# Waiting for the gathers of a tile in four groups on GpSimd

## The chip, the cores and the metric

The kernel runs on one core of one Trainium2 chip. The metric is the device time of the whole kernel in microseconds; each version is timed in several runs and the median is given. One more execution is recorded by the hardware profiler; the rows below come from that one.

## The reference

Two layers on a batch of 8 images of 56 x 56 positions with 128 channels, all in float32. The first is a deformable convolution followed by a small MLP; the second is causal attention and a layer of 8 experts of which each token takes two. What matters here is the deformable part:

```python
xp = x @ w_in + b_in
h = gelu(batch_norm(depthwise_conv3x3(x)))
offset = h @ w_off + b_off            # 4 groups x 9 points x (x, y)
mask = softmax(h @ w_msk + b_msk)     # over the 9 points
y = dcn_core(xp, offset, mask) @ w_out + b_out
x = x + gamma1 * layer_norm(y)
x = x + gamma2 * layer_norm(mlp(x))
```

`dcn_core` samples, for each output position, group and point, the image of that group (32 channels) at a shifted place by bilinear interpolation: four corners, each weighted, times the mask, and sums over the nine points. The places depend on the data, so the corners must be gathered.

## The kernel before

The 25,088 positions are cut into 196 tiles of 128 positions. A position needs 36 samples (4 groups x 9 points). Two of them (`DENSE = 2`) are worked out in another way, with matmuls; the other 34 (`FETCHED`) are gathered from a table in HBM, `column_table`, that holds at each place the values of a column of two positions, so that one index brings 4 corners of 32 channels (512 bytes) to a partition.

For each tile GpSimd (POOL) issues 34 indirect DMAs (line 723), one for each sample, each with 128 indices and 64 KB. They write into `ring`, which has 4 slots (`RING`), one for a tile; all 34 of a tile add 16 to the semaphore `gathered[r]` of its slot when they land. Before a tile POOL waits until the tile's indices have been loaded (`iw_in`, line 720, and the event of line 721). The loop over tiles is a hardware loop of 49 iterations in three ranges (line 739), with four tiles unrolled in it.

A tile is handed to VectorE (DVE) by the semaphore `tile_ready`. In the kernel before, POOL waits for the landing of tile t behind the sixth gather (e = 5) of tile t + 1 (lines 728 and 733) and then raises `tile_ready` (line 734). The first such event tells of no tile, so DVE waits for t + 2 (line 1075). The last tile has a wait and an event behind the loop (lines 741 and 742).

DVE multiplies a tile's corners by their weights (line 1080), sums them (lines 1092 and 1096) and then raises `ring_free` (line 1101). SyncE waits for that before it loads the indices and weights of the tile four later into the slot (`ring_load`, lines 620 and 622), for which POOL's wait on line 720 stands. The rest of the work (the front of the convolution for images ahead, the dense samples, the MLP of the tiles that are done, attention and experts of the image pair before) is interleaved with the tiles in one order that is written out by hand (`timeline`, line 439) and that all engines but POOL follow. POOL has nothing to do but the gathers once its constants have been loaded.

The places in the code that the change and the prediction touch: `fill_ring` (line 717), the loop and the final event (lines 737 to 742), and `multiply` (line 1070).

Of the kernel before, what the change touches and what calls it, by code (L numbers as in the profile page):

```python
# [34 lines left out]
PRIMED = 16  # L35
RING = 4
# [12 lines left out]
MAGIC = 1597463007.0  # L49
DENSE = 2  # L50
FETCHED = GP - DENSE
DY = 4
VALID = DY - 1
NB = (POS + 2 * VALID - 1) // (2 * VALID)
STRIPES = (POS + VALID - 1) // VALID
APART = 2.5
ROWS_KEPT = 2 + DY
STAGES = NB // 2
# [29 lines left out]
def per_parity(j):  # L88

    return (NJ + 1) // 2 if j % 2 == 0 else NJ // 2  # L90


def build(nc, x, w, consts, out):
    N = x.shape[0]
    NTOK = N * TOK
    TILES = NTOK // 128
# [14 lines left out]
    def sb(name, shape, dt=F32):  # L111
        return ctx.enter_context(nc.sbuf_tensor(name, shape, dt))

    def sem(name):
        return ctx.enter_context(nc.semaphore(name))

    with ctx:
# [41 lines left out]
        w_out4 = sb("w_out4", [128, C])  # L159
        stripes = sb("stripes", [2 * PAD, NB, DY * CG])  # L160
        drow = sb("drow", [TT, LEAD, DENSE, NT, ROWS_KEPT])
# [7 lines left out]

        ring = sb("ring", [128, RING, FETCHED * CORNERS, CG])  # L170
        x0 = ring[0:TT].rearrange("p r e c -> p (r e c)")[:, 0:NJ * NT * C]\
# [57 lines left out]

        wts_p = bank[WTS_BANK][:, 0:FETCHED * CORNERS]  # L230
        zeros = kT[0:PAD, 0, 0:2 * C]
# [6 lines left out]
        iw_out = [sem(f"iw_out{i}") for i in range(2)]  # L238
        iw_in = sem("iw_in")
        passed = sem("passed")  # L240
        table_zeroed = sem("table_zeroed")
        x0_in = [sem(f"x0_in{j}") for j in range(NJ)]
        ident_in = sem("ident_in")
# [5 lines left out]
        gathered = [sem(f"gathered{i}") for i in range(RING)]  # L249
# [26 lines left out]
        tile_ready = sem("tile_ready")  # L276
# [82 lines left out]
        def zero_borders(eng, n, count):  # L359

            for y0, below in ((0, 0), (POS - 1, 1)):
                eng.dma_start(table_v[n, y0, :, 1:1 + IMG, below].rearrange("g x d -> x g d"),
                              zeros[0:IMG, 0:G * CG].rearrange("p (g d) -> p g d", g=G)).then_inc(count, 16)
            for x_ in (0, PAD - 1):
                eng.dma_start(table_v[n, :, :, x_].rearrange("y g b d -> y g (b d)"),
                              zeros[0:POS, :].rearrange("p (g d) -> p g d", g=G)).then_inc(count, 16)
# [314 lines left out]
        @block.gpsimd  # L681
        def _(pool):
            def const(dst, src):
                pool.dma_start(dst, src).then_inc(cst_in, 16)
                NCONST[0] += 1

            pool.memset(zeros, 0.0).then_inc(zeroed, 1)
            pool.wait_ge(zeroed, 1)
            pool.dma_start(gidx[:, :], consts["gidx"]).then_inc(gathered[RING - 1], 16)
            zero_borders(pool, 0, border_out)  # L690
            with nc.allow_non_contiguous_dma("constants"):
                const(w_out[:, :], w["w_out"])
                const(w_fc1[:, :], w["w_fc1"])
                const(w_fc2[:, :, :], w["w_fc2"].rearrange("(m p) c -> p m c", p=C))
                const(b_fc1[:, :], w["b_fc1"].rearrange("(m p) -> p m", p=C))
                for k, (g_, a_, c_) in enumerate((("gamma1", "ln1_g", "ln1_b"), ("gamma2", "ln2_g", "ln2_b"))):
                    const(gamma[:, k, :], w[g_].partition_broadcast(128))
                    const(ln_a[:, k, :], w[a_].partition_broadcast(128))
                    const(ln_c[:, k, :], w[c_].partition_broadcast(128))
                const(wqT, w["WqT"])  # L700
                const(wkT, w["WkT"])
                const(wv[:, 0:C], w["Wv"])
                const(wv_row, w["Wv"][0].partition_broadcast(C))
                const(w_rt[:, :], w["router_w"])
                const(w_ex[:, :, :], w["expert_w"].rearrange("e d c -> d e c"))
                const(b_ex[:, :], w["expert_b"])
                const(causal[:, :], consts["causal"])
                const(b_rt[:, :], w["router_b"].partition_broadcast(TT))
                const(dcol[:, :], consts["dense"])
                const(w_out4[:, :], w["w_out4"])  # L710
            for n in range(1, TABLES):
                zero_borders(pool, n, table_zeroed)
            pool.wait_ge(border_out, 16 * BORDERS)
            for par in range(2):
                pool.wait_ge(table_out[par], STORES * per_parity(par))

            def fill_ring(q, source):
                for r in range(RING):

                    pool.wait_ge(iw_in, q * (RING * 32) + (r + 1) * 32)  # L720
                    pool.sem_inc(tile_begun, 1)
                    for e in range(FETCHED):
                        pool.indirect_dma_start(  # L723
                            ring[:, r, e * CORNERS:(e + 1) * CORNERS, :].rearrange("p s c -> p (s c)"), None,
                            source, bass.IndirectOffsetOnAxis(ap=idx_r[:, r, e:e + 1], axis=0),
                        ).then_inc(gathered[r], 16)
                        if e == 5:


                            if r:  # L730
                                pool.wait_ge(gathered[r - 1], q * (16 * FETCHED) + 16 * FETCHED)
                            else:
                                pool.wait_ge(gathered[RING - 1], q * (16 * FETCHED) + PRIMED)
                            pool.sem_inc(tile_ready, 1)  # L734


            ends = [(n + 1) * TOK // 128 // RING for n in range(TABLES - 1)] + [TILES // RING]
            for n in range(TABLES):
                with pool.Fori(ends[n - 1] if n else 0, ends[n]) as q:
                    fill_ring(q, table[0:(n + 1) * POS * G * PAD])  # L740
            pool.wait_ge(gathered[RING - 1], 16 * FETCHED * (TILES // RING) + PRIMED)
            pool.sem_inc(tile_ready, 1)


        @block.scalar
        def _(act):
# [37 lines left out]
            def mlp(s, n, half, last, fronts, n_att, between, then):  # L784
                k0, k1 = PARTS[half]
                cols_ = (k1 - k0) * 128
                if last or not n_att:
                    turned_tile(s * BLK + k1 - 1)
                act.wait_ge(x1_turned, FIRST + s * 2 + half + 1)
                act.activation(x1T[:, 0:cols_], bank[half][:, 0:cols_], ACT.Copy).then_inc(x1T_kept, 1)  # L790

                act.wait_ge(fc2_made, FIRST + s * 2 + half)
                for c in range(NH):
                    act.wait_ge(fc1_made, FIRST + s * (2 * NH) + half * NH + c + 1)
                    act.activation(hid[:, c, 0:cols_], bank[FC1_BANKS[c % 2]][:, 0:cols_], ACT.Gelu,
                                   bias=b_fc1[:, c:c + 1]).then_inc(hid_kept, 1)
                if between:
                    p, _, k = between
                    keep_weights(p, n, k + 1)
# [25 lines left out]
            def widen_weights(gd, d):  # L825

                act.wait_ge(d_placed, FIRST + gd * DENSE + 1)
                act.activation(t1[:, :, :].rearrange("p t (r c) -> p t r c", r=DY),
                               drow[:, gd % LEAD, d, :, 2:].unsqueeze(3).broadcast_to([TT, NT, DY, CG]), ACT.Copy)                    .then_inc(d_weights_wide, 1)

# [141 lines left out]
        def _(dve):  # L972
# [97 lines left out]
            def multiply(p, n, k):  # L1070

                t = p * PAIR_TILES + n * BLK + k
                r = t % RING

                dve.wait_ge(tile_ready, t + 2)

                dve.wait_ge(y_turned, FIRST + t - (1 if k % BLK else 0))
                dve.wait_ge(wts_kept, FIRST + t + 1)
                corners = ring[:, bass.ds(r, 1)].rearrange("p o e c -> p (o e) c")
                dve.tensor_tensor(  # L1080
                    corners, corners, wts_p.unsqueeze(2).broadcast_to([128, FETCHED * CORNERS, CG]), ALU.mult)\
                    .then_inc(weighted, 1)
# [20 lines left out]
            def tile(p, n, k):  # L1103
                multiply(p, n, k)
                sum_up(p, n, k)
# [85 lines left out]
            def attention(i, j, h, s, fronts, first, second, now, ahead):  # L1191
# [3 lines left out]
                if first:  # L1195

                    multiply(*first)
# [144 lines left out]
            def dense_rows(i, j):  # L1342
# [17 lines left out]
                step.wait()  # L1360
                for dy in range(DY):
                    step.did(dve.tensor_scalar(rows[:, :, :, 2 + dy], inside, float(dy), None, ALU.subtract))
# [108 lines left out]
        def _(pe):  # L1471
# [113 lines left out]
            def attention(i, j, h, s, fronts, first, second, now, ahead):  # L1585
                g = i * NJ + j
                u0 = units(i, j, 0)
                if now:
                    di, _, gd = dense_chunk(*now)
# [274 lines left out]
```

## Time and profile before

| | us |
|---|---|
| median of 3 runs | 8637.97 |
| lowest and highest | 8636.15, 8639.47 |
| the profiled execution | 8616.38 |
| its span, from the first to the last instruction | 8614.6 |

| engine | busy us | share of the span |
|---|---|---|
| PE (matmul) | 6140.9 | 71% |
| DVE (VectorE) | 5242.1 | 61% |
| ACT (ScalarE) | 2958.6 | 34% |
| POOL (GpSimd) | 6355.5 | 74% |

The DMA engines are busy about a quarter of the span. Waits, events and thresholds that an engine's sequencer works out are not counted as busy; they appear as POOLq, DVEq or SPq. A gather's busy time on POOL is the time in which it is issued; its data land later, and the landing shows as "DMA ring<-column_table,idx_r" where the chain of waits passes through it.

### The profile page before, as it was taken

The page shows a single profiled execution, that of the slowest core. Times are in us where ns is not written, and L with a number is a line of the kernel's source. Part 1 is how long each engine was busy: PE and PEld are TensorE (multiplying, and loading weights), DVE is VectorE, ACT ScalarE, POOL GpSimd, SP SyncE. Part 2 cuts the span into 40 slices and gives each one's busy share as a digit, 9 for nine tenths or more (in the row PEclk, how much of TensorE's full clock was granted, in tenths as well). Part 3 has the DMA queues.
Part 4 walks back from the last instruction along what each step waited for, and adds up shares of the span by engine and source line. Part 5 has one row for each costly group of instructions (what it writes and reads, how often), then busy time and mean ns, then how long its engine had stood idle before and what let it go on. Part 6 is the DMA issues. An engine that isn't in the chain of part 4 may idle for free.

```text
span 8614.6 us, 76938 instructions
## 1 busy us (share of the span) xinstructions
PE 6140.9 (71%) x22738; PEld 3480.8 (40%) x22738; DVE 5242.1 (61%) x11181; ACT 2958.6 (34%) x6012; POOL 6355.5 (74%) x6703
## 2 busy tenths in 40 slices
PE   6557686667876687667786678866878577766667
PEld 3334344334443344334443334433444344443334
DVE  5656656656565666666576657656666565565553
ACT  3323333333433243333333333423334233333322
POOL 6777777777777777777777777777777777777770
PEclk7778898888988798878888888878888787887788
DMA  4222222222222222222222222222222222222220
GB/s 107 70 65 67 73 65 70 66 69 70 65 72 66 68 71 65 72 68 66 69 72 66 70 62 75 68 68 67 65 75 67 67 66 67 60 60 62 60 60 9
DMA packets 676667, 575.36 MB, mean 67 GB/s; under 512 B 392666, under 2 KB 569026, under 8 KB 676304
## 3 DMA queue, kind: packets, MB, share of 16 engines
q0 software_dynamic: 214928, 439.68, 17.1%
q1 hardware_dynamic: 460704, 130.97, 6.8%
q8 instruction: 183, 3.00, 0.1%
q14 instruction: 180, 1.47, 0.1%
q10 hardware_dynamic: 672, 0.24, 0.0%
HBM read 500.41 MB, written 69.97 MB: 66 GB/s over the span
## 4 chain that ended last, share of the span: by engine, by line
POOL 59%; issue 21%; PE 9%; DVE 6%; DMA 4%; ACT 1%; SPq 0%; POOLq 0%; DVEq 0%; another core or an unknown queue 0%; ACTq 0%
POOL ring L723 59%; DMA ring<-column_table,idx_r 3%; PE bank L1614 2%; PE bank L1652 1%; DVE ring L1080 1%; PE bank L1638 1%; DVE y L1092 1%; PE bank L1519 1%; PE bank L1795 1%; PE bank L1774 1%; DMA wts_r<-corner_weight 0%; PE bank L1580 0%; PE bank L1691 0%; PE bank L1575 0%; ACT arena L809 0%
## 5 line engine op out<-in xcount | busy, mean ns | idle before, releaser
L723 POOL DMA_INDIRECT ring<-column_table,idx_r x6664 | 6331.4, 950 | 2058.0 <-issue 1988.2
L1080 DVE TENSOR_TENSOR ring<-ring,bank 128x4352 f32<-128x4352 f32 x196 | 918.5, 4686 | 1113.6 <-POOLq L734 1102.4
L1092 DVE TENSOR_REDUCE y<-ring 128x96 f32<-128x3456 f32 x196 | 1191.7, 6080 | 18.7 <-remote 15.5
L1519 PE MATMUL bank<-arena,stripes 116*128 116x448 f32 x2240 | 1022.9, 585 | 234.3 <-ACT arena L812 128.3
L809 ACT ACTIVATE arena<-places,dcol 116x448 f32<-116x448 f32 x1120 | 680.3, 655 | 837.8 <-DVE places L1168 830.9
L1652 PE MATMUL bank<-pT,xh 112*128 112x448 f32 (+3 forms) x1792 | 779.2, 517 | 0.8
L1638 PE MATMUL bank<-qT,kT 128*112 128x448 f32 (+3 forms) x1792 | 759.2, 509 | 6.1 <-ACT qT L867 1.2
L873 ACT ACTIVATE pT<-bank 112x448 f32<-112x448 f32 (+3 forms) x896 | 453.2, 506 | 855.4 <-PE bank L1638 611.8
L1614 PE MATMUL bank<-kT,qT 128*112 128x448 f32 (+3 forms) x1792 | 691.0, 526 | 53.0 <-ACT qT L855 35.5
L1519 PEld LDWEIGHTS bank<-arena,stripes 116*128 116x128 f32 x2240 | 416.6, 203 | 710.0 <-issue 424.0
L1240 DVE RECIPROCAL rinv<-bank 112x2 f32<-112x2 f32 x112 | 18.7, 167 | 1095.0 <-PE bank L1666 1093.6
L1219 DVE TENSOR_REDUCE cmax<-bank 112x1 f32<-112x448 f32 (+3 forms) x896 | 505.7, 579 | 252.5 <-PE bank L1614 153.8
L961 ACT ACTIVATE arena<-bank,gate 112x128 f32<-112x128 f32 x1792 | 482.7, 372 | 418.8 <-DVE gate L1413 173.0
L812 ACT ACTIVATE arena<-arena,dcol 116x896 f32<-116x896 f32 x560 | 583.4, 1042 | 18.3
L1774 PE MATMUL bank<-w_ex,xnT 128*112 128x512 f32 x896 | 563.0, 760 | 25.0 <-ACT arena L961 25.0
L1719 PE MATMUL bank<-xpad,diag 128*128 128x448 f32 x1008 | 456.4, 612 | 102.6 <-issue 55.1
L1691 PE MATMUL bank<-w_in,xflat 128*112 128x128 f32 x448 | 95.3, 381 | 578.2 <-DVE places L1168 551.3
L1614 PEld LDWEIGHTS bank<-kT,qT 128*112 128x112 f32 x1792 | 310.0, 182 | 416.4 <-issue 255.8
L1795 PE MATMUL bank<-arena,ident 112*112 112x128 f32 x3584 | 471.0, 287 | 0.0
L1638 PEld LDWEIGHTS bank<-qT,kT 128*112 128x112 f32 x1792 | 313.0, 177 | 334.9 <-issue 305.9
L1795 PEld LDWEIGHTS bank<-arena,ident 112*112 112x112 f32 x3584 | 424.3, 184 | 31.2 <-issue 3.7
L1652 PEld LDWEIGHTS bank<-pT,xh 112*128 112x128 f32 x1792 | 317.4, 192 | 270.3 <-issue 248.1
(189 smaller groups left out, 7414.5 us busy)
## 6 DMA issues: line engine op xcount, KB each, us to landing
ring<-column_table,idx_r POOLq DMA_INDIRECT x6664
column_table<-proj SPq DMA_DIRECT2D x196, 112.0 KB
corner_weight<-wts_s SPq DMA_DIRECT2D x56, 252.0 KB, 3.3
wts_r<-corner_weight SPq DMA_DIRECT2D x196, 72.0 KB
tin<-tokens SPq DMA_DIRECT2D x56, 224.0 KB, 3.1
out<-xn SPq DMA_DIRECT2D x56, 224.0 KB, 2.6
xin<-in_x SPq DMA_DIRECT2D x49, 224.0 KB, 3.9
x<-in_x SPq DMA_DIRECT2D x28, 256.0 KB, 3.2
```

Of the source, the lines that this page charges most:

```text
L723: pool.indirect_dma_start(ring[:, r, e * CORNERS:(e + 1) * CORNERS, :].rearrange("p s c -> p (s c)"), None, source, bass.IndirectOffsetOnA ...
L809: act.activation(pair[:, k * CH:(k + 1) * CH], place[d], ACT.Abs, bias=dcol[0:2 * PAD, 2 * stage + k:2 * stage + k + 1]).then_inc(d_distan ...
L812: act.activation(pair, pair, ACT.Relu, bias=dcol[0:2 * PAD, NB:NB + 1], scale=-1.0)\
L1080: dve.tensor_tensor(corners, corners, wts_p.unsqueeze(2).broadcast_to([128, FETCHED * CORNERS, CG]), ALU.mult)\
L1092: step.did(dve.tensor_reduce(y[:, k % BLK % 2, 0:(G - 1) * CG].rearrange("p (g c) -> p g c", c=CG), terms[:, 0:whole].rearrange("p (g e) c ...
L1219: dve.tensor_reduce(cmax[:, q, c:c + 1], bank[S_BANKS[m % 3]][0:TT, 0:keys(j, c, q)], AX.X, ALU.max).then_inc(s_read, 1)
L1519: pe.matmul(bank[SUM_BANKS[d]][:, 0:CH], stripes[0:rows, k, :], hats2[item % HAT_PAIRS][0:rows, k % 2 * CH:(k % 2 + 1) * CH], start=(k == ...
L1614: ins = pe.matmul(scores[0:TT, 0:n], qT[:, q * TT:(q + 1) * TT], kT[:, c, 0:n], start=True, stop=(c < j))
L1638: ins = pe.matmul(scores[0:TT, q0:CH], kT[:, c, t * TT:(t + 1) * TT], qT[:, q0:CH], start=True, stop=(c < j))
L1652: pe.matmul(bank[1][:, q0:CH], xh[:, b, :], pT[:, b % 2, q0:CH], start=(b == 0), stop=(b == blocks(j) - 1)).then_inc(px_made, 1)
L1774: pe.matmul(bank[EXPERT_BANKS[m % 3]][0:TT, :], xnT[:, m // 2 * TT:(m // 2 + 1) * TT], w_ex[:, 4 * (m % 2):4 * (m % 2) + 4, :], start=True ...
L1795: ins = pe.matmul(total, ident[0:TT, 0:TT], picked[:, t % 2, e], start=False, stop=(e == NE - 1))
```

## The change

The 34 gathers of a tile are cut into four groups that end behind the 9th, 18th, 26th and 34th. Behind each group POOL waits until all gathers of the tile so far have landed, and raises a semaphore that nothing waits for (`pool_passed`). Behind the fourth it raises `tile_ready` for this same tile. The wait behind the sixth gather and the one behind the loop are gone, and DVE waits for t + 1.

```diff
+GROUP_ENDS = (9, 18, 26, FETCHED)
...
+            def landed(r, count):
+
+                return 16 * count + (PRIMED if r == RING - 1 else 0)
+
             def fill_ring(q, source):
                 for r in range(RING):
...
                         ).then_inc(gathered[r], 16)
-                        if e == 5:
-
-
-                            if r:
-                                pool.wait_ge(gathered[r - 1], q * (16 * FETCHED) + 16 * FETCHED)
-                            else:
-                                pool.wait_ge(gathered[RING - 1], q * (16 * FETCHED) + PRIMED)
-                            pool.sem_inc(tile_ready, 1)
+                        if e + 1 in GROUP_ENDS:
+                            pool.wait_ge(gathered[r], q * (16 * FETCHED) + landed(r, e + 1))
+                            pool.sem_inc(pool_passed, 1)
+                    pool.sem_inc(tile_ready, 1)
...
-            pool.wait_ge(gathered[RING - 1], 16 * FETCHED * (TILES // RING) + PRIMED)
-            pool.sem_inc(tile_ready, 1)
...
-                dve.wait_ge(tile_ready, t + 2)
+                dve.wait_ge(tile_ready, t + 1)
```

## Rows read from the trace of the kernel before

**Rows 1.** The page: busy time of the engines; the chain that ended last, by engine.

```profile
PE 6140.9 (71%) x22738; PEld 3480.8 (40%) x22738; DVE 5242.1 (61%) x11181; ACT 2958.6 (34%) x6012; POOL 6355.5 (74%) x6703
...
POOL 59%; issue 21%; PE 9%; DVE 6%; DMA 4%; ACT 1%; SPq 0%; POOLq 0%; DVEq 0%; another core or an unknown queue 0%; ACTq 0%
```

**Rows 2.** The page's groups: busy us, mean ns of one | idle before, what ended it.

```profile
L723 POOL DMA_INDIRECT ring<-column_table,idx_r x6664 | 6331.4, 950 | 2058.0 <-issue 1988.2
```

**Rows 3.** Line 723 alone: duration ns min/median/max, first and last start; idle us, times.

```profile
L723 POOL DMA_INDIRECT ring<-column_table,idx_r x6664: 940/944/1427, 52.3 to 8413.4; - x196
...
  issue: 1988.2, 6524
...
  DMA wts_r<-corner_weight: 31.1, 13
```

**Rows 4.** Chain of waits where POOL's queue opens tile 188: start us, us, what.

```profile
8058.27 0.03 POOLq L739
8058.30 0.03 issue
8058.33 0.05 POOLq L739
8058.39 0.17 issue
8058.55 0.09 POOL ring L723
8058.64 0.05 issue
8058.69 0.02 POOLq L721
```

**Rows 5.** POOL in order of time, 8072 to 8075: start us, us, ..., [idle before].

```profile
8072.29 0.94 POOL L723 DMA_INDIRECT ring<-column_table,idx_r  x1 [0.30 <-issue]
8073.54 0.94 POOL L723 DMA_INDIRECT ring<-column_table,idx_r  x1 [0.31 <-issue]
```

**Rows 6.** Chain of waits: the multiplies of tiles 187, 192 and 195.

```profile
8074.83 0.02 issue
8074.85 4.69 DVE ring L1080
...
8313.38 4.70 DVE ring L1080
...
8461.50 4.70 DVE ring L1080
```

**Rows 7.** Chain of waits: the first and the last of 111 landings in it.

```profile
223.26 2.36 DMA ring<-column_table,idx_r
225.62 0.02 issue
225.65 0.02 POOLq L734
...
7987.05 2.46 DMA ring<-column_table,idx_r
7989.50 0.02 issue
7989.52 0.02 POOLq L734
```

**Rows 8.** A tile's last gather on POOL, and line 734 alone around its landing.

```profile
4147.78 0.94 POOL L723 DMA_INDIRECT ring<-column_table,idx_r  x1 [0.30 <-issue]
...
L734 POOLq EVENT_SEMAPHORE  x1: 17/17/17, 4153.6 to 4153.6; - x1
```

**Rows 9.** Waits of DVE: us in total, times, longest us.

```profile
DVE ring L1080 <- POOLq L734: 1102.4, 86, 24.1
```

**Rows 10.** The first gathers: lines 721 and 733 from 51 to 60, and POOL's timeline.

```profile
L721 POOLq EVENT_SEMAPHORE  x1: 17/17/17, 51.5 to 51.5; - x1
...
L733 POOLq FUSED_REGOPS  x1: 48/48/48, 54.4 to 54.4; - x1
...
52.32 1.04 POOL L723 DMA_INDIRECT ring<-column_table,idx_r  x1 [27.41 <-DMA wts_r<-corner_weight]
53.66 0.99 POOL L723 DMA_INDIRECT ring<-column_table,idx_r  x1 [0.31 <-issue]
54.96 0.94 POOL L723 DMA_INDIRECT ring<-column_table,idx_r  x1 [0.30 <-issue]
```

**Rows 11.** Chain of waits at a tile's border within an iteration of the loop.

```profile
4005.49 0.03 POOLq L720
4005.53 0.04 issue
4005.57 0.02 POOLq L721
```

More of the change, by code:

```diff
@@ L240, in build @@
         passed = sem("passed")
+        pool_passed = sem("pool_passed")
         table_zeroed = sem("table_zeroed")
```

## The prediction

> **What bounds the kernel now.** I read the page's busy shares and chain first: PE is busy 71%, DVE 61%, POOL 74%, and the chain that ended last lies 59% on POOL's gathers, with 21% "issue" [rows 1]. POOL looks a quarter idle; the groups of instructions say why it is not: 6664 gathers are busy 6331 us and nearly all idle time before them, 1988 us, is "issue" [rows 2]. The line's own view splits it: a gather takes 940 ns at the least and 944 in the median, and 6524 of them have idle time before them that nothing ended, 0.30 us each [rows 3]. The first starts at 52.3, the last at 8413.4, so (8413.4 - 52.3) / 6663 = 1.255 us a gather without one real pause, 42.66 us a tile of 34. POOL is the bound, by issuing; whatever it loses is lost.
>
> Next the old wait (L728, L733, event at L734). The chain shows POOL's queue opening tile 188 at 8058.69 (L721) [rows 4], while POOL itself began that tile's first gather at 8073.54 and tile 187's last one at 8072.29 [rows 5]: the queue stands a dozen gathers ahead of the engine. It pushes six gathers of the new tile, then stops until the old tile's last gather has landed, 8074.83, where DVE's multiply of tile 187 starts [rows 6]; POOL goes on through the six at its cadence. So today's wait costs POOL nothing, and a tile is already handed over when its last gather lands, not seven microseconds later.
>
> How late that landing is: where the chain crosses the wait it shows "DMA ring", 2.36 us from the start of the last gather the first time and 2.46 the last, 111 pieces of 2.43 in the mean, with L734 0.02 behind [rows 7]. Less the 0.94 of the gather, it lands 1.49 after its issue ends. Taking L734 against its last gather for all 195 tiles the mean is 1.65 to the event, because fourteen come 2.3 us or more after; the latest has L734 at 4153.6 for a gather that began at 4147.78, 4.9 after its end [rows 8].
>
> **The change, part by part.** *The old wait and its event at e = 5, and the last one behind the loop, go.* They cost POOL nothing, as shown, so nothing is won. DVE's count becomes t + 1 for t + 2: the dummy event of tile 0 is gone, and the event means the same landing. Its 1102 us of waits in 86 tiles [rows 9] are for POOL's pace, and grow with it.
>
> *Four waits a tile are added, each for a gather pushed just before.* Behind the waiting instruction stand the next group's gathers (and, behind the fourth, the event that DVE waits for, the wait for the tile's indices and the next tile's gathers). Nothing is left in the queue to run meanwhile: POOL finishes what it has, idles until the landing, and then must be fed again. Per wait: 1.65 us from the end of the last gather to the event, then from an event to the first gather out of an empty queue. For that the trace has one real case, the first gather: L721's event at 51.5, the gather at 52.32, 0.82 [rows 10]. It is plausible as a steady price: pushing six gathers lasted until L733 at 54.4, 2.9 / 6 = 0.48 each, and POOL's own 0.30 between gathers comes on top. The other end is 0.30, the pause between gathers that are already queued (the nearest rows of a gather starting, [rows 5]); it would need the push to cost nothing, so I take 0.82 and keep 0.30 for the range. The gap becomes 1.65 + 0.82 = 2.47 against 0.30 now: 2.17 us a wait.
>
> The landing is bounded by its own rows: 1.49 (the chain's) below, and above all waits as late as the latest, 4.9, which I take for no more than one or two in ten. The push of a group is no further cost: at 0.48 it stays ahead of the 1.25 a gather takes.
>
> The Trainium skill, "DMA: Bandwidth & Descriptors", section "Anatomy of one DMA — SWDGE (gpsimd) path", gives a DMA from GpSimd a fixed 2.0 us and its bytes at 436 GB/s, 2.15 us for 64 KB, most of it the confirmation of the last write. From a gather's start the trace measured 2.43 [rows 7]; by the page's figure every wait would be 0.28 cheaper or, with the late landings, 0.44, and the estimate 210 to 330 us lower. The trace decides; it says of both that a wait behind each group buys that confirmation 784 times in series.
>
> *Events at a tile's border.* L720's threshold and L721's event, now passed a dozen gathers ahead, come after the drain: 4005.49 to 4005.59, 0.10 [rows 11], plus one event more (tile_ready), about 0.07 by the same rows: 0.17 for three tiles in four. The fourth has the loop's end: L739 at 8058.27 to L721's end at 8058.71, 0.44 [rows 4], with the event 0.51. Thresholds of the new waits are worked out while the queue stands and cost nothing. The wait for indices (L720) has 12 gathers' worth less lead, but POOL comes 9 us a tile later; it found them landed before (of the 13 pauses put down to that load, 31.1 us, the start's is 27.4 [rows 3, 10] and the rest 0.31 each) and does so after.
>
> *How much of it counts.* The chain leaves POOL at tile 187: multiply at 8074.85, right at the landing. From there to the end, 540 us, it runs through the others; the multiply of tile 192 comes at 8313.38 and that of 195 at 8461.50, 238.5 and 386.65 behind tile 187 [rows 6], where POOL's landings are 5 x 42.66 = 213 and 341 behind. So the sum:
> - waits up to tile 187's landing: 188 x 4 - 1 = 751, x 2.17 = 1630 us;
> - borders: 141 x 0.17 + 47 x 0.51 = 48 us;
> - tail: a tile is now 42.66 + 4 x 2.17 + 0.25 = 51.6 us. Tile 192 lands 258 behind 187, 19.5 past its old multiply; tile 195 at 412.7 against 386.65 + 19.5: 6.5 more. 26 us.
>
> Together 1704. The profiled execution took 8616.38, so 10,320; the median of the timed runs stands 21.6 above the profiled one, so **10,340**. Nothing covers it: POOL had no slack; the other engines have more afterwards.
>
> **Rivals.** (a) *Cheap restart*: queued instructions start 0.30 after the event and landings are all 1.49 (with the event's 0.02): 1.51 a wait, 751 x 1.51 = 1134, borders 48, tail about 6: 9,825. For: the 0.30 is what 6,524 gathers show. Against: the one restart from an empty queue shows 0.82. (b) *Dear landings*: mid-tile groups land beside other traffic, or the restart is longer; 0.5 more a wait gives 751 x 0.5 = 376, 10,720. For: [rows 8]; against: thirteen of fourteen landings are near 1.5. With every wait as in [rows 8] it would be about 12,850; I see no reason.
> (c) *Not slower*: the standing queue itself slows the gathers (engine and queue sharing something), and after a drain they go faster. It decides at 8.9 us a tile, 0.26 a gather: the 1.255 must fall under 0.99. If the pause of 0.30 went altogether, 6664 x 0.30 = 2000 less 1704 gives about 8,340. For: nearly every period of 1.25 has a full queue behind it. Against: the first gathers out of an empty queue start 1.34 and 1.30 apart [rows 10], slower, not faster, and no gather took less than 940 ns [rows 3]. (d) *The waits don't hold POOL* (queue passes them as it does today's): 8,640. Against: today six gathers stand behind the awaited one; the change leaves none.
>
> **How the numbers follow.** Forecast 0.70 (10,100 to 10,550), (a) and what lies between 0.14, (b) 0.11, (c) 0.03, (d) 0.02. The range takes in (a) and most of (b): 9,820 to 10,700. A change under 0.2% (17 us) cannot be told from none here. Faster 0.03, same 0.02, slower 0.95.
>
> **What would show it.** In the profile after: POOL's gathers still at 944 ns, in 784 places a pause near 2.5 us before one, ended by "DMA ring"; the tile's period 51.6; POOL's busy share near 61%; DVE's wait on the event in more than 86 tiles. The pauses in mid-tile give (a) or (b) directly; a gather period under 1.2 within a group would mean (c), no pauses (d). I am wrong in mechanism if POOL's pauses are there and the time is not up by their sum.

## The result, and the profile after

The changed kernel takes 10294.2 us (median of 8 runs, 10284.4 to 10296.9) against 8635.7 for the kernel before, timed with it (8633.6 to 8639.5): a ratio of 1.1918, 95% interval 1.1905 to 1.1931. That is 1659 us slower; 1704 was forecast, and 10,340 for the time.

The page after, the same lines as [rows 1 and 2]: the span, the engines' busy time, the chain by engine, and the gathers, which are now on line 729 (busy us, mean ns of one | idle time before them and what ended most of it).

```profile
span 10289.8 us, 78015 instructions
...
PE 6214.3 (60%) x22738; PEld 3518.6 (34%) x22738; DVE 5237.1 (51%) x11181; ACT 2965.1 (29%) x6012; POOL 6364.0 (62%) x6703
...
POOL 53%; issue 25%; DMA 20%; PE 2%; DVE 1%; SPq 0%; POOLq 0%; ACT 0%; DVEq 0%; another core or an unknown queue 0%; ACTq 0%
...
L729 POOL DMA_INDIRECT ring<-column_table,idx_r x6664 | 6339.9, 951 | 3767.7 <-issue 2311.3
```

The busy time of POOL, DVE and ACT is within 9 us of what it was, PE's is 73 us and its weight loads' 38 us (1%) longer; the shares fell because the span grew. What grew is POOL's idle time before the gathers, from 2058.0 to 3767.7: 1709.7 us. And DMA, 4% of the chain before, is 20%: the landings of [rows 7], which POOL's queued gathers used to hide, now stand in the chain themselves. The line's own view answers to [rows 3]:

```profile
L729 POOL DMA_INDIRECT ring<-column_table,idx_r x6664: 941/947/1427, 52.3 to 10131.7; - x196
...
  issue: 2311.3, 6076
  DMA ring<-column_table,idx_r: 1426.7, 586
```

A gather takes 947 ns in the median for 944. The view puts 586 of the long pauses down to the landing; before the first gather of a tile other instructions of the queue stand between the landing and the gather, and such a pause is counted under "issue". From the first and last start the account closes: the gathers run 52.3 to 10131.7 instead of 52.3 to 8413.4, 1718.3 longer, of which 1709.7 are idle and 8.5 are gathers a nanosecond longer; behind the last one there are 158 us in place of 201, so the span is 1675 longer. (The profiled execution of before lay 19 below its median and that of the changed kernel 2 below, so the medians differ by 1659.)

Two pauses in the chain of waits after, one in mid-tile and one at a tile's border (start us, us, what):

```profile
4002.08 2.47 DMA ring<-column_table,idx_r
4004.55 0.02 issue
4004.57 0.02 POOLq L735
4004.59 0.73 issue
4005.32 0.95 POOL ring L729
...
4014.27 2.43 DMA ring<-column_table,idx_r
4016.70 0.02 issue
4016.72 0.02 POOLq L735
4016.74 0.06 issue
4016.80 0.02 POOLq L736
4016.82 0.06 issue
4016.88 0.03 POOLq L726
4016.91 0.04 issue
4016.96 0.02 POOLq L727
4016.98 0.73 issue
4017.71 0.95 POOL ring L729
```

The chain goes from a gather's start to its landing (2.47, where its issue takes 0.95), 0.02 to L735's event, 0.75 from there to the next gather. At the border three more instructions of the queue stand between: L736's event, the threshold of L726 and L727's event, 0.24 from L735's start to L727's. Counted over the whole trace there are 783 pauses over 0.4 us before a gather, 2.49 in the mean (2.33 in the median, one in ten over 2.89): 1.65 from the end of a gather to the event and 0.75 from the last event to the next gather, the rest at borders.

DVE's waits for a tile, the row of [rows 9]:

```profile
DVE ring L1080 <- POOLq L736: 2774.8, 141, 33.0
```

It waits in 141 tiles for 86: the longer wait is POOL's pace passed on.

### The profile page after: what moved, and what is told of

The parts are those of the page before. It is cut to its first block, busy times and chain, and to the rows that moved or that the text cites. A ratio compares the mean times of both kernels' runs of the same rounds, so it can differ in the third digit from the quotient of the medians.

```text
span 10289.8 us, 78015 instructions
## 1 busy us (share of the span) xinstructions
PE 6214.3 (60%) x22738; PEld 3518.6 (34%) x22738; DVE 5237.1 (51%) x11181; ACT 2965.1 (29%) x6012; POOL 6364.0 (62%) x6703
## 4 chain that ended last, share of the span: by engine, by line
POOL 53%; issue 25%; DMA 20%; PE 2%; DVE 1%; SPq 0%; POOLq 0%; ACT 0%; DVEq 0%; another core or an unknown queue 0%; ACTq 0%
POOL ring L729 53%; DMA ring<-column_table,idx_r 19%; PE bank L1614 0%; PE bank L1652 0%; PE bank L1638 0%; SPq L529 0%; DVE y L1092 0%; DVE ring L1080 0%; POOLq L735 0%; PE bank L1774 0%; PE bank L1795 0%; PE bank L1519 0%; POOLq L741 0%; PE bank L1580 0%; POOLq L726 0%
## 5 line engine op out<-in xcount | busy, mean ns | idle before, releaser
L729 POOL DMA_INDIRECT ring<-column_table,idx_r x6664 | 6339.9, 951 | 3767.7 <-issue 2311.3
L1519 PE MATMUL bank<-arena,stripes 116*128 116x448 f32 x2240 | 1048.3, 597 | 490.2 <-DVE part L1176 380.5
L1719 PE MATMUL bank<-xpad,diag 128*128 128x448 f32 x1008 | 479.9, 638 | 136.3 <-issue 88.9
L1691 PEld LDWEIGHTS bank<-w_in,xflat 128*112 128x112 f32 x448 | 89.1, 282 | 1137.7 <-DVE places L1168 1111.9
```

The source lines that it names most:

```text
L729: pool.indirect_dma_start(ring[:, r, e * CORNERS:(e + 1) * CORNERS, :].rearrange("p s c -> p (s c)"), None, source, bass.IndirectOffsetOnA ...
L1519: pe.matmul(bank[SUM_BANKS[d]][:, 0:CH], stripes[0:rows, k, :], hats2[item % HAT_PAIRS][0:rows, k % 2 * CH:(k % 2 + 1) * CH], start=(k == ...
```

## The experiments

The theory: POOL sends its gathers one behind the other without a break, so a wait in its queue costs exactly what the gathers queued behind the awaited one do not cover. With L from the end of a gather to the event of its landing (1.65 in the mean), 0.75 from event to gather, and n gathers of 1.256 in between, the pause is the larger of 0.30 and L + 0.75 - 1.256 n. A, the first rival: the landing grows with the gathers in flight, so that the size of the groups matters. B, the second: a wait and its event cost by themselves, whatever is queued. The kernel before took 8625.6 us beside the first four experiments and 8624.4 beside the last two; all differences of the experiments are against these. Where a fence shows a gather of an experiment, its columns are start us, us, engine, line and, in brackets, the idle time before it.

**e1_one_wait: one wait a tile.**

```diff
-GROUP_ENDS = (9, 18, 26, FETCHED)
+GROUP_ENDS = (FETCHED,)
```

> One wait a tile, behind the 34th gather, in place of four. Theory (the queue behind the wait is empty, and each wait costs its landing and a restart in series): the pause at a tile's border is the 2.65 us that the changed kernel shows there, against 0.30; 188 x 2.34 = 440, nothing in the tail (a tile is 45.0 us, tile 192 lands 225 behind tile 187 and is not waited for): about 9,075. Rival A (the landing waits for the data of all gathers in flight, so a group of 34 waits longer than one of 9): the pause is longer than 2.65 and the time above 9,150. Rival B (the cost is not in the waits one by one): anything not near a quarter of the change's 1,659 us.

Measured: 9075.1, ratio 1.0521 (1.0503 to 1.0538), 449.5 more than before. 440 more was expected: that the time itself agrees to a tenth of a microsecond is luck, since the kernel before was 10 us faster beside this run. The pauses (195) are 2.73 in the mean, 2.65 expected, and 2.57 in the median for 2.55 at the borders of the changed kernel. Behind 34 gathers the event comes 1.66 after the last one's end, where the changed kernel has 1.65. The theory's number holds, A's does not. The rival that this expectation calls B, a cost that is not in the waits one by one, fails too: a quarter of the waits costs 27% of the change's 1659. B as it is worded above also asks for a quarter, so this run does not touch it; e3 and e4 do.

**e2_every: a wait behind every gather.**

```diff
-GROUP_ENDS = (9, 18, 26, FETCHED)
+GROUP_ENDS = tuple(range(1, FETCHED + 1))
```

> A wait behind every gather, 34 a tile. Theory: each costs what one of four costs, mid-tile pauses of 2.43 us and 2.65 at the border: a tile is 34 x 0.951 + 33 x 2.43 + 2.65 = 115.2 us, 196 of them from 52.3 on and 157 us behind the last: about 22,790. Rival A (the landing grows with the gathers in flight): with one in flight the pauses are clearly shorter than 2.43, say 2.0 or less, and the time is 20,000 or less.

Measured: 22394 (one run). POOL's gathers in order of time:

```profile
4002.51 0.94 POOL L729 DMA_INDIRECT ring<-column_table,idx_r  x1 [2.23 <-DMA ring<-column_table,idx_r]
4005.66 0.94 POOL L729 DMA_INDIRECT ring<-column_table,idx_r  x1 [2.21 <-DMA ring<-column_table,idx_r]
4008.89 0.94 POOL L729 DMA_INDIRECT ring<-column_table,idx_r  x1 [2.29 <-DMA ring<-column_table,idx_r]
```

Every gather has its pause, 2.38 in the mean over 6663, where 2.43 was expected: 0.05 times 6663 is most of the 400 us that the forecast was too high. With one gather in a group the event comes 1.55 after its end in the median, 1.54 in the changed kernel and with 34 (e1); in the mean 1.58 for 1.65 and 1.66, since late landings are rarer there; why was not tried. So the landing is a delay of the last gather, not work of the group; A is gone. The rows say why large groups could not differ: a gather begins every 1.256 us and has landed some 2.5 after its start, so that hardly more than two are ever under way.

**e3_behind1 and e4_behind3: the same four waits, with gathers queued behind the awaited one.** Each group adds to a semaphore of its own, `group_in[r][k]`, and its wait stands `BEHIND` gathers later; the fourth stands in the next tile, like the wait of the kernel before. The core of the edit, against the kernel before (1 in place of 3 for e3):

```diff
+BEHIND = 3
...
-                        ).then_inc(gathered[r], 16)
-                        if e == 5:
+                        ).then_inc(group_in[r][sum(e >= x for x in GROUP_ENDS)], 16)
+                        if e == BEHIND - 1:
...
+                        if e + 1 - BEHIND in GROUP_ENDS[:3]:
+                            k = GROUP_ENDS.index(e + 1 - BEHIND)
+                            pool.wait_ge(group_in[r][k], q * (16 * GROUP_SIZES[k]) + 16 * GROUP_SIZES[k])
+                            pool.sem_inc(pool_passed, 1)
```

> The same four waits a tile for the same four groups, but each stands one gather later in the queue, so one gather is queued behind the awaited one (each group adds to a semaphore of its own). Theory: the gather that stands there covers 1.255 us of each pause: from the landings of the changed kernel and 0.75 from event to gather, 0.84 us a wait remain, 751 x 0.84 = 630: about 9,270. Rival B (a wait and its event cost by themselves, whatever is queued): near the 10,294 of the changed kernel.

Measured: 9267.9, ratio 1.0746 (1.0728 to 1.0764), 642 more than before; 630 was expected. A pause in POOL's timeline:

```profile
4005.74 0.95 POOL L727 DMA_INDIRECT ring<-column_table,idx_r  x1 [0.30 <-issue]
4007.69 0.94 POOL L727 DMA_INDIRECT ring<-column_table,idx_r  x1 [1.00 <-DMA ring<-column_table,idx_r]
4008.93 0.94 POOL L727 DMA_INDIRECT ring<-column_table,idx_r  x1 [0.30 <-issue]
```

The gather at 4005.74 is the one that stands behind the awaited one; the pause behind it is 1.00 where it was 2.3 to 2.5, and 1.16 in the mean of 783: 0.85 over the ordinary 0.30.

> The same four waits, each three gathers later in the queue. Theory: three queued gathers cover 3.77 us, more than nearly every landing and restart (0.01 us a wait remain from the late ones): 751 x 0.01 = 6 us, about 8,640, the same as the kernel before. Rival B (each wait and its event cost by themselves): 200 us or more above that.

Measured: 8633.6 (10 runs, 8630.6 to 8638.6), ratio 1.0009 (1.0000 to 1.0019), 8 more than before, 6 expected. All four waits of a tile are still there, with their events, and cost next to nothing; B is gone. One of them in the chain of waits:

```profile
4010.84 2.47 DMA ring<-column_table,idx_r
4013.31 0.02 issue
4013.33 0.02 POOLq L742
4013.35 0.07 issue
4013.42 0.95 POOL ring L727
```

The landing is as late as ever, 2.47 from the gather's start, but the gather at 4013.42 starts 0.07 behind the event, faster than any restart: it had been queued already, and POOL's timeline has 0.30 before it as before any other. Only 12 pauses over 0.4 us are left in the trace.

**e5_before_e0: the kernel before, its wait five gathers earlier.**

```diff
-                        if e == 5:
+                        if e == 0:
```

> The kernel before with its one wait behind the first gather of the next tile (e = 0) in place of the sixth. Theory: one gather covers 1.255 of a wait of 1.65 + 0.75: 0.84 us remain a tile, 188 x 0.84 = 158: about 8,795. The rival by which a tile is handed over earlier and so gains something (the wait stands five gathers earlier in the queue): not slower than 8,636.

Measured: 8782.2, ratio 1.0182 (1.0165 to 1.0199), 158 more than before, 158 expected. One wait a tile with one gather of cover; the 195 pauses are 1.15 in the mean. Nothing is gained by a wait that stands earlier in the queue, since the event means the same landing.

**e6_issued: the queue emptied without a landing.** The kernel before, and four waits a tile for the end of issue, with a semaphore that GpSimd raises when a gather's issue ends:

```diff
                             source, bass.IndirectOffsetOnAxis(ap=idx_r[:, r, e:e + 1], axis=0),
+                            engine_sem=issued if e + 1 in GROUP_ENDS else None,
                         ).then_inc(gathered[r], 16)
...
+                        if e + 1 in GROUP_ENDS:
+                            pool.wait_ge(issued, q * (RING * len(GROUP_ENDS)) + r * len(GROUP_ENDS)
+                                         + GROUP_ENDS.index(e + 1) + 1)
+                            pool.sem_inc(pool_passed, 1)
```

> The kernel before, with its wait at e = 5, and besides four waits a tile at the changed kernel's places for the end of issue of the gather just pushed (a semaphore that GpSimd itself raises when a gather's descriptors are written), not for its landing. It empties the queue as the change does but leaves the landing out. Theory (restart 0.75 from event to gather whatever the event is): pauses of 0.8 to 1.1 us, 751 x (0.5 to 0.8) + 48 at the borders: 9,060 to 9,290. Rival (the whole price is the landing, the restart is hidden): pauses of 0.30 and 8,640. Rival (the restart is dear and the landing is not): near 10,294.

Measured: 9022.8, ratio 1.0462 (1.0444 to 1.0479), 398 more than before. That is under the theory's 9,060 to 9,290, which stood for 423 more at the least: it had allowed for pauses of 0.8 or more, with an event later than it is, and the kernel before was about 13 us faster beside this run than in the sum. One wait in the chain:

```profile
4009.33 0.95 DMA ring<-column_table,idx_r
4010.29 0.02 issue
4010.31 0.02 POOLq L742
4010.33 0.73 issue
4011.06 0.94 POOL ring L726
```

The profile calls the gather itself "DMA ring" here, since the semaphore belongs to it; its 0.95 is the issue, not a landing. The event comes 0.03 after, the next gather 0.75 after the event: the pause is 0.78, and 751 x (0.84 - 0.30) = 406 with the borders in the mean of 0.84. So of the change's pause of 2.49 the landing is 1.65, the restart 0.75 and the rest the borders'; both rivals on this split fall.

The idle time before the gathers, from the pages, beside the times:

```profile
L729 POOL DMA_INDIRECT ring<-column_table,idx_r x6664 | 6333.7, 950 | 2532.2 <-issue 2490.3
```
```profile
L727 POOL DMA_INDIRECT ring<-column_table,idx_r x6664 | 6336.7, 951 | 2726.4 <-issue 1791.3
```
```profile
L727 POOL DMA_INDIRECT ring<-column_table,idx_r x6664 | 6335.8, 951 | 2070.1 <-issue 1911.8
```
```profile
L723 POOL DMA_INDIRECT ring<-column_table,idx_r x6664 | 6337.1, 951 | 2222.9 <-issue 1968.4
```
```profile
L726 POOL DMA_INDIRECT ring<-column_table,idx_r x6664 | 6327.8, 950 | 2480.7 <-issue 1855.0
```

These are e1, e3, e4, e5 and e6 in this order.

| kernel | waits a tile, gathers queued behind | idle over before's 2058.0 | time over before |
|---|---|---|---|
| the change | 4, none | 1709.7 | 1659 |
| e1_one_wait | 1, none | 474.2 | 450 |
| e3_behind1 | 4, one | 668.4 | 642 |
| e4_behind3 | 4, three | 12.1 | 8 |
| e5_before_e0 | 1, one | 164.9 | 158 |
| e6_issued | 4, none, no landing | 422.7 | 398 |

Nearly all that POOL loses the kernel loses. The few per cent less are the last tiles, where the chain has left POOL. None of these beats the kernel before, and no place for its wait could: in its trace no gather but the first has more than 0.32 us idle before it, so the wait is already free.

## Why the prediction was right

- *POOL bounds by issuing.* Right: its busy time did not move, its idle time grew by 1710 and the time by 1659, while the other engines mostly waited longer.
- *The old wait costs nothing, and a tile is handed over at its landing.* Right: the same wait five gathers earlier costs 158 us (e5), so it was the gathers queued behind it that made it free.
- *The landing, 1.65 from the end of a gather to the event.* Right: 1.65 in the mean of 783. It had been read at the tiles' borders alone, and in the changed kernel it is 1.58 there and 1.68 in mid-tile; that the mean of both meets it to the hundredth is luck.
- *The restart, 0.82 from one row, against 0.30 in rival (a).* The row pointed the right way: it is 0.75 in the median of the 783 pauses, 0.83 or less in 95 of 100, with a landing or without (e6). What it consists of was not tried; that 0.48 for a push and 0.30 of POOL's own add up to about as much remains an estimate from [rows 10].
- *The borders, 0.17 and 0.51 more.* A little low: the rows above have 0.24 at a border, and the pauses' medians are 2.52 there and 2.86 at the loop's end against 2.30 in mid-tile, 0.22 and 0.56 more. In the mean they are only 0.12 and 0.48 more (2.56 and 2.92 against 2.44), because the late landings lie more in mid-tile.
- *The sum.* 2.53 a wait with the borders was forecast and 2.49 measured: 751 times the difference is some 30 us. The term mis-sized most is the restart, 0.07 too dear, some 50 us in all; the borders, too cheap, and the gathers, a nanosecond longer each, give some of it back, which is luck. Tile 187 is multiplied at 9725.69 in place of 8074.85, 1651 later; 1678 were forecast. Of the 46 us by which 10,340 is too high some 28 lie in the sum. The other part is the 21.6 added for the timed runs: the changed kernel's median stands only 2 above its profiled execution.
- *The tail, 26 us.* Tile 195's multiply now waits for its landing:

```profile
9725.69 4.69 DVE L1080 TENSOR_TENSOR ring<-ring,bank 128x4352 f32<-128x4352 f32 x1 [31.36 <-POOLq L736]
...
10134.18 4.69 DVE L1080 TENSOR_TENSOR ring<-ring,bank 128x4352 f32<-128x4352 f32 x1 [4.59 <-POOLq L736]
```

In these rows of DVE's timeline it lies 408.5 behind tile 187's, where [rows 6] have 386.65 and the forecast had 413; from tile 187 to the end are 564.1 us for 539.7, 24.4 more.
- *Rival (b), dear landings*: late ones exist, one pause in ten is over 2.89, and landings in mid-tile do come later than at the borders, but by 0.1 us and not 0.5; the late ones were in the mean that was used. *Rival (c), a queue that slows the gathers*: within a group the pauses are 0.30 as before and a gather takes 947 ns; nothing came back. *Rival (d)* would need queued gathers, and e4 shows that then it is true.
- The Trainium skill's 2.0 us and the bytes at 436 GB/s ("DMA: Bandwidth & Descriptors", section "Anatomy of one DMA — SWDGE (gpsimd) path") make an estimate of 2.15 for a gather; the chains above have 2.43 and 2.47 from a gather's start to its landing, so the trace's own figure was the one to use. The Trainium skill says there that most of the 2.0 us is the confirmation of the last write. The trace of this case does not agree. These are three stretches of the landing at 4002.08: from the end of the issue on, while the DMA engines move its data, and from then to the event (start and end us, us, busy us of PE, PEld, DVE, ACT and POOL, granted clock, busy share of the DMA engines, GB/s):

```profile
4003.03:4003.70 0.67, 0.67 (x3) 0.37 (x2) 0.04 (x1) 0.00 (x0) 0.00 (x0) 1.00 0.00 0
4003.70:4004.25 0.55, 0.55 (x2) 0.18 (x1) 0.00 (x0) 0.00 (x0) 0.00 (x0) 1.00 0.48 149
4004.25:4004.57 0.32, 0.32 (x2) 0.17 (x1) 0.00 (x0) 0.00 (x0) 0.00 (x0) 1.00 0.00 0
```

Over the 783 waits, in the median, a gather's first packet of data starts 0.71 behind the end of its issue, its last packet ends 1.19 behind it, and the event comes at 1.54. So nearly half of the landing passes before any data moves and 0.35 behind the last packet. How it would grow with a gather's bytes no run shows.

## What to carry to other kernels

A wait in an issuing engine's own queue costs the landing it waits for, plus the restart, minus the work that is queued behind the awaited transfer, and nothing once that work is longer: here the pause is 1.65 + 0.75 - 1.256 n, but not under the ordinary 0.30. Three gathers behind the awaited one were enough, one left 0.85 us a wait and none cost 2.2; two were not tried. Look at how far the queue stands ahead of the engine before moving such a wait; the place of the wait decides, not the number of waits. A busy share of 74% can be a full engine: its idle time was a fixed 0.30 before every gather.

## What the runs showed of the hardware that was not expected

In e2_every the pause before a tile's twelfth gather is 3.2 us in nearly every tile, 3.24 in the mean of 196, where its neighbours have 2.3 to 2.5; one of them in POOL's timeline:

```profile
4619.59 0.94 POOL L729 DMA_INDIRECT ring<-column_table,idx_r  x1 [3.18 <-issue]
```

The landing before it is on time, 1.55 in the median; the event is 1.65 ahead of the gather instead of 0.75, in all four tiles of the loop. What takes the 0.9 us at this place is open.

At the loop's end the pause is 4.87 in the mean, for 2.92 in the changed kernel, and there the trace shows a load of instructions. These are the rows for one queue of such loads on the pages of the changed kernel and of e2_every (packets, MB, share of the DMA engines):

```profile
q14 instruction: 180, 1.47, 0.0%
...
q14 instruction: 389, 3.19, 0.0%
```

Of e2_every's 48 pauses at the loop's end, 41 have a packet of this queue in them and last 5.0 to 5.5 us; the seven without one last 2.7 to 2.9, like those of the changed kernel. (Of the 196 pauses before the twelfth gather only 9 have one.) With 34 waits a tile the loop is longer, and its jump back then mostly goes with a load of instructions and a pause some 2.4 us longer. That the load is what holds POOL there is argued from this agreement; no run took it away.
